# A three-level wavelet convolution on one core: units 3 and 4 finish in the next period, level 2 follows units 1 and 2

**Trace summary.** One profiled execution on the slowest core, in us unless ns is written; L12 is line 12 of the kernel. 1 busy time (PEld: TensorE's weight loads), 2 busy tenths in 40 slices (PEclk: granted clock), 3 DMA queues, 4 the chain that ended last, 5 costly groups with the idle time before them and its releaser, 6 DMA issues.

```text
span 1926.8 us, 92681 instructions
## 1 busy us (share of the span) xinstructions
PE 1790.6 (93%) x41696; PEld 1665.3 (86%) x41696; DVE 1485.9 (77%) x2790; ACT 983.0 (51%) x1520; POOL 962.4 (50%) x966
## 2 busy tenths in 40 slices
PE   0589999999999999999999999999999999999997
PEld 0478889889999998989998989989989898999996
DVE  7387778778888887878787878787868787878864
ACT  6345455545555554545454545455545554555552
POOL 0045454545455554545464545464646464646554
PEclk9999999999999999999999999999999999999998
DMA  7856667666767777676766776767767766677743
GB/s 160 267 144 181 196 189 202 179 200 187 206 192 201 196 197 202 183 208 174 201 187 180 198 201 185 208 180 197 194 187 192 201 190 182 189 203 197 199 128 110
DMA packets 148216, 364.77 MB, mean 189 GB/s; under 512 B 24656, under 2 KB 61520, under 8 KB 147536
## 3 DMA queue, kind: packets, MB, share of 16 engines
q1 hardware_dynamic: 147824, 358.86, 66.8%
HBM read 194.56 MB, written 164.20 MB: 186 GB/s over the span
## 4 chain that ended last, share of the span: by engine, by line
POOL 37%; issue 36%; PE 22%; DMA 2%; ACT 1%; DVE 1%; SPq 0%; DVEq 0%; POOLq 0%
POOL X L325 30%; PE O L683 13%; POOL N L316 8%; PE A L683 4%; PE S L676 3%; PE S L696 1%; ACT EC L365 1%; DMA table<-EC 1%; DMA table<-XHL 1%; PE S L708 0%; DMA TW<-table 0%; DMA out<-X 0%; DVE X L650 0%; POOL XHL L334 0%; SPq L228 0%
## 5 line engine op out<-in xcount | busy, mean ns | idle before, releaser
L683 PE MATMUL O<-TW,XHL 128*128 128x192 f16 (+3 forms) x24192 | 1155.7, 217 | 23.4 <-issue 12.8
L683 PEld LDWEIGHTS O<-TW,XHL 64*128 64x128 f16 (+1 forms) x24192 | 1016.3, 96 | 101.2 <-issue 62.3
L325 POOL TENSOR_TENSOR X<-X,N 112x448 f32<-112x448 f32 x762 | 764.2, 1042 | 7.5
L316 POOL TENSOR_TENSOR N<-N 112x448 f32<-112x448 f32 x192 | 194.6, 1035 | 888.9 <-ACT N L410 888.9
L549 DVE TENSOR_TENSOR XHL<-S,XHL 128x448 f16<-128x448 f32 x672 | 395.1, 619 | 277.1 <-ACT XHL L373 276.7
L373 ACT ACTIVATE XHL<-S 128x448 f16<-128x448 f32 x672 | 334.9, 542 | 421.0 <-PE S L676 314.0
L572 DVE SCALAR_TENSOR_TENSOR X<-O,X 112x896 f32<-112x896 f32 (+2 forms) x480 | 481.9, 1004 | 76.8 <-PE O L683 72.6
L508 DVE BATCH_NORM_STATS2 ST<-X 112x6 f32<-112x448 f32 x768 | 440.5, 615 | 20.9 <-DMA X<-in_x 19.0
L683 PE MATMUL A<-TW,XH 64*128 64x80 f16 (+5 forms) x8256 | 403.5, 199 | 21.6 <-issue 21.6
L397 ACT ACTIVATE XN<-X,NB,RG 112x1024 f32<-112x1024 f32 (+1 forms) x288 | 387.0, 1376 | 1.3 <-DVE SQ L544 1.3
L683 PE MATMUL A<-TW,XL 64*128 64x96 f16 (+6 forms) x4128 | 371.2, 199 | 8.0 <-issue 7.8
(11 more groups left out here) (57 smaller groups left out, 297.0 us busy)
## 6 DMA issues: line engine op xcount, KB each, us to landing
X<-in_x SPq DMA_DIRECT2D x384, 392.0 KB
out<-X SPq DMA_DIRECT2D x384, 392.0 KB
TW<-table SPq DMA_DIRECT2D x384, 72.0 KB, 3.9
TW<-table SPq DMA_DIRECT2D x384, 30.0 KB, 3.5
table<-X SPq DMA_DIRECT2D x1, 2895.0 KB, 24.1
table<-EC SPq DMA_DIRECT2D x1, 2895.0 KB, 35.0
table<-XHL SPq DMA_DIRECT2D x1, 2400.0 KB, 14.3
table<-X SPq DMA_DIRECT2D x1, 579.0 KB, 15.0
```

The lines of the kernel that those rows point to most:

```text
L316: op = nc.gpsimd.tensor_tensor(v, v, n, ALU.add)
L325: op = nc.gpsimd.tensor_tensor(v, v, n, ALU.add)
L683: op = nc.tensor.matmul(bank, lhs, rhs, start=not begun[0], stop=True, skip_group_check=True)
```

**Old kernel.**

- time, median of 3 runs: 1908.8 us (1908.79 to 1924.05)
- the profiled execution: its own time, its span: 1929.63 us, 1926.8 us
- TensorE busy, mean granted clock: 1790.6 us (93%), 0.988
- TensorE weight loads busy: 1665.3 us
- VectorE busy: 1485.9 us (77%)
- ScalarE busy: 983.0 us (51%)
- GpSimd busy: 962.4 us (50%)
- mean DMA rate: 189 GB/s

**Computes.**

```python
def _L0_conv_ref(x, base_w, base_b, base_scale, wconv_w, wscale):
    cur = x
    for i in range(3):
        co = haar2d(cur)                       # ll, lh, hl, hh at half size
        cur = co[:, :, 0]
        flat = dwconv(co.reshape(B, 4 * C, h, w), wconv_w[i]) * wscale[i]
        level_coeffs.append(flat.reshape(B, C, 4, h, w))
    next_ll = zeros
    for i in (2, 1, 0):
        next_ll = ihaar2d(level_coeffs[i].at[:, :, 0].add(next_ll))
    return dwconv(x, base_w) * base_scale + base_b + next_ll

x = x + _L0_conv_ref(group_norm(x, 32 groups), ...)   # 3 channels to a group
```

**Change tried.**

`outer` and `inner` of units 3 and 4 are issued at the start of the next period (`ending`), with `outer_1` between the two `inner` parts; the last period is followed by an `ending` of its own. Level 2, three pieces, stands behind `inner` of unit 2 and is no longer interleaved with units 3 and 4. The transposes follow level 2. VectorE's `final(3)`, `final(4)` move to the next period, and its statistics are cut in other pieces; ScalarE's `n2_out` stands ahead of the `high_t` group.

```diff
+            def ending(ch, begun):
+                outer(ch, 3, begun[3])
+                outer(ch, 4, begun[4])
+                inner(ch, 3, begun[3]).then_inc(o_done, 1)
+                outer_1(ch)
+                inner(ch, 4, begun[4]).then_inc(o_done, 1)
+
-            def period(ch):
+            def period(ch, before):
...
+                if ch > 0:
+                    ending(ch - 1, before)
                 pe.wait_ge(tw_in[ch % 2], (ch // 2 + 1) * (16 * TWN))
...
                 wait(pe, fin, at(UNITS, ch, -1))
                 outer(ch, 0, begun[0])
-                if ch > 0:
-                    outer_1(ch - 1)
                 inner(ch, 0, begun[0])
...
                 inner(ch, 2, begun[2])
-                own(ch, 2, begun[2]).then_inc(o_done, 1)
-                if more:
-                    transposes(ch + 1, 0)
-                    transposes(ch + 1, 1)
-                wait(pe, fin, at(UNITS, ch, 2))
-                own(ch, 3, begun[3])
-                if more:
-                    transposes(ch + 1, 2)
-                    transposes(ch + 1, 3)
-                outer(ch, 3, begun[3])
                 begun2 = [[False], [False]]
                 wait(pe, h2_low, at(1, ch, 1))
                 wait(pe, n1_evac, at(1, ch))
                 side_by_side(level_2(ch, 0, TOP, 0, 0, begun2), level_2(ch, 0, BOTTOM, 1, 32, begun2))
-                inner(ch, 3, begun[3]).then_inc(o_done, 1)
-                wait(pe, fin, at(UNITS, ch, 3))
-                outer(ch, 4, begun[4])
                 top, bottom = side_by_side(level_2(ch, 1, TOP, 0, 16, begun2), level_2(ch, 1, BOTTOM, 1, 48, begun2))
                 top.then_inc(top_done, 1)
                 bottom.then_inc(bottom_done, 1)
-                inner(ch, 4, begun[4])
-                wait(pe, bottom_done, at(6, ch, 6))
+                wait(pe, bottom_done, at(6, ch, 4))
                 for op in level_2(ch, 1, TOP, 1, 16, begun2):
                     pass
                 op.then_inc(l2_done, 1)
                 if more:
+                    transposes(ch + 1, 0)
+                    transposes(ch + 1, 1)
+                own(ch, 2, begun[2]).then_inc(o_done, 1)
+                if more:
+                    transposes(ch + 1, 2)
+                    transposes(ch + 1, 3)
+                wait(pe, fin, at(UNITS, ch, 2))
+                own(ch, 3, begun[3])
+                if more:
                     transposes(ch + 1, 4, group_of(ch) + 1 if fresh else None)
                     transposes(ch + 1, 5)
-                own(ch, 4, begun[4]).then_inc(o_done, 1)
+                wait(pe, fin, at(UNITS, ch, 3))
+                own(ch, 4, begun[4])
```

On VectorE, and `normalise` and `high_t` on ScalarE:

```diff
+                if ch > 0:
+                    final(ch - 1, 3)
+                    final(ch - 1, 4)
+                if ch % GC == 2 and more:
+                    stats_scale(ch + 1, group_of(ch) + 1)
                 if stats:
-                    chan_stats(ch + 4, 0, 4)
+                    chan_stats(ch + 4, 0, 2)
...
-                final(ch, 3)
...
-                final(ch, 4)
...
                     normalise(ch + 1, 0)
+                    normalise(ch + 1, 1)
                 high_2(ch)
                 if more:
-                    normalise(ch + 1, 1)
                     normalise(ch + 1, 2)
-                    for g in range(4):
-                        high_t(ch + 1, g)
                 n2_out(ch)
                 if more:
-                    for g in (4, 5, 6):
+                    for g in range(NG):
                         high_t(ch + 1, g)
```

More of the change, by code:

```diff
@@ L591, in _ @@
                 fresh = ch % GC == 1 and not past_end(ch + 2)
+                if ch > 0:
[3 more added lines that the diff above has]
+                    stats_scale(ch + 1, group_of(ch) + 1)
                 if stats:
-                    chan_stats(ch + 4, 0, 4)
+                    chan_stats(ch + 4, 0, 2)
                 for h in range(2):
                     low_1(ch, h)
+                if stats:
+                    chan_stats(ch + 4, 2, 3)
                 final(ch, 0)
                 if stats:
-                    chan_stats(ch + 4, 4, 6)
+                    chan_stats(ch + 4, 3, 5)
                 low_2(ch)
+                if stats:
+                    chan_stats(ch + 4, 5, 6)
                 final(ch, 1)
                 if stats:
-                    chan_stats(ch + 4, 6, 7)
-                final(ch, 2)
+                    last = chan_stats(ch + 4, 6, 8)
                 if more:
@@ L606, in _ @@
                         low_t(ch + 1, g).then_inc(t_low, 1)
-                if stats:
-                    last = chan_stats(ch + 4, 7, 8)
+                if fresh:
+                    stats_mean(last, group_of(ch) + 1)
+                final(ch, 2)
                 if more:
@@ L611, in _ @@
                         low_t(ch + 1, g).then_inc(t_low, 1)
-                if fresh:
-                    stats_mean(last, group_of(ch) + 1)
-                final(ch, 3)
-                if more:
                     op = low_t(ch + 1, 4)
@@ L632, in _ @@
                     op.then_inc(t_low, 1)
-                    if fresh:
-                        stats_scale(ch + 2, group_of(ch) + 1)
                 if ch == 0:
@@ L638, in _ @@
                     chan_stats(4, 0, 8)
+            final(C - 1, 3)
+            final(C - 1, 4)
             wait(dve, n1_evac, at(1, C - 1, 1))
@@ L750, in inner @@
             def inner(ch, v, begun):
-                wait(pe, top_done, at(6, ch, v + 1))
-                wait(pe, bottom_done, at(6, ch, v + 1))
+                n = v + 1 if v < 3 else v + 2
+                wait(pe, top_done, at(6, ch, n))
+                wait(pe, bottom_done, at(6, ch, n))
                 width = REACH[v][1] - REACH[v][0]
@@ L861, in period @@
                 own_1(ch, range(4, NG), begun1)
+                return begun
             pe.wait_ge(consts_in, 80)
@@ L868, in _ @@
                 transposes(0, g)
+            begun = None
             for ch in range(C):
-                period(ch)
-            outer_1(C - 1)
+                begun = period(ch, begun)
+            ending(C - 1, begun)
 def kernel(x, L0_conv_base_w, L0_conv_base_b, L0_conv_base_scale, L0_conv_wconv_w, L0_conv_wscale):
```

**Effect.** Run time went up by 8.8%.

The changed kernel takes 2082.6 us (median of 4 runs, 2076.43 to 2088.84) against 1909.0 us: ratio 1.0881, 95% interval 1.0832 to 1.093. It is slower by about 174 us, or 1.8 us in each of 96 periods. The profiled execution of the kernel before took 1929.6 us, 20 us over its median, so the two profiles lie only 148 us apart (spans of 2074.6 and 1926.8 us).

What follows compares the result with a forecast made beforehand. The prediction took TensorE to bound the kernel. Three new waits, 0.6 us a period, less 0.16 saved gave at most 0.43 us, 41 us in all; half, 21 us, was added to reach 1930 us, range 1900 to 1952.

Steps and rivals of the forecast that it cites:

- The direction: Whole kernel: forecast slower, with chances 0.51 for slower by over 1%, 0.33 for within 1%, 0.16 for faster by over 1%.
- the three uncovered waits: TensorE: inner(0) for outer(0) and last level-2 piece, about 0.17 us each; outer(0) for final(3), about 0.25; together 0.6.
- No engine with slack can return time, so the change is worth what it does to TensorE's own sequence.: Whole kernel: TensorE, busy 1790.6 of 1926.8 us, bounds it, so only its matmul order was counted.
- The removed stretch of matmuls on halves of the array: TensorE: one of three half-array stretches per period goes, saving 0.16 us a period, 15 us in 96 periods.
- 0.43 us a period as the full sum: TensorE: added waits of 0.6 us less the saved 0.16 cost at most 0.43 us a period, 41 us.
- part of the new waits may overlap: TensorE: new waits may partly fall into its short gaps, in which it waited for nothing shown.
- I take half: Whole kernel: because of that possible overlap, 21 us was forecast in place of at most 41 us.

**Why the prediction was wrong.**

The forecast was 1930 us with a range of 1900 to 1952; the time is 2082.6 us, 174 us above before. The direction and the three uncovered waits were right; two steps failed. The main cause is one that the forecast did not have: a chain of small VectorE operations came to lie under GpSimd's adds and was held by them, which accounts for 84 of the 174 us. The rest is mostly waits of TensorE for its own parts and for final(3), for which the forecast had too little.

- **The step that failed first and cost most: "No engine with slack can return time, so the change is worth what it does to TensorE's own sequence."** An engine with slack cannot return time, but it can take some. The change moves the chain that ends the group statistics (`stats_scale`) to the next period, behind final(3) and final(4), where GpSimd is adding. Four of its one-column operations read two operands from SBUF and then took 0.82 to 0.93 us each in place of 0.16 us, each ending with one of GpSimd's adds. That is 2.9 us more in every third period, ahead of the `low_1` that TensorE's haar_2 waits for. Shown by holding GpSimd's adds until the chain had ended, with the chain left in place: the four fell back to 0.16 us and the ratio from 1.0881 to 1.0363, which is 84 us by the medians (2082.6 to 1998.3). This is the main cause, about half of the loss or somewhat more. A part of it, by estimate at most 27 us, came by way of TensorE's granted clock, which had a mean of 0.981 with the hold and of 0.994 without.

  By the Trainium skill (page "SBUF — State Buffer", section "SBUF: two separate sides"), a VectorE operation with two SBUF inputs and a GpSimd operation that reads SBUF share a port pair under an exclusive lock, held for the whole instruction. The traces agree, in three numbers: 0.82 to 0.93 us in the mean with a GpSimd add running, 0.16 us without, and 0.15 us for a reciprocal of the same chain, with one SBUF operand, that ran wholly inside an add.

- **The removed stretch of matmuls on halves of the array: 0.16 us a period forecast.** The two changes between the whole array and halves that went, at inner(2) and at the third transposes, gave back 0.10 us each in the median (479 to 383 ns both), 0.19 us together. Right in size.

- **The three waits: 0.17, 0.17 and 0.25 us forecast, 0.33, 0.16 and 0.35 us measured.** Outer(0) up to inner(0) went from 373 to 703 ns, the second piece of level 2 from 345 to 505, and inner(4) with the wait for final(3) behind it from 250 to 603. Of this last, 0.26 us went when haar_1 was put there to cover the wait (603 to 346 ns); what stayed, 0.10 us, is as much as a change between halves and the whole array cost above, and haar_1 brings one. The wait of inner(0) for outer(0) was mis-sized by half: the forecast took the length of one matmul and nothing for what comes on top until TensorE goes on. A fourth place was missed: inner(3) follows outer(3) behind only the 12 matmuls of outer(4), which went from 233 to 343 ns. The four come to 0.95 us, less 0.19 us returned 0.76.

- **The second step that failed: 0.43 us a period as the full sum, and "part of the new waits may overlap" the short gaps, "I take half".** The sum of the parts' medians grew by 0.76 us, from 18.31 to 19.07; mean less medians was 0.76 us before and 0.75 us with GpSimd held, so the short gaps stayed as they were and the waits came on top. Even without the hold, then, the forecast of 21 us, or 41 at most, was too low: with GpSimd's adds held the ratio of 1.0363 is 69 us on 1909. The half was a guess that no row bore out. When the waits were covered again, though, only about half of what the medians gave back came back in the time (0.64 us a period, 61 us, against 27 to 30 us), so waits and irregular delays are not independent.

That the uncovered waits cost time, and do not only show where time is lost, follows from a pair of kernels with the adds held and the same work on VectorE and GpSimd: with the waits open the time was 2004.2 us (ratio 1.0467), and with other parts set between a part and the one that waits for it 1973.8 us (1.0283). A first try at the same without moving VectorE's statistics was slower instead, 2019.5 us (1.0477), since TensorE then waited for VectorE's low_2, final(0) and low_1, though VectorE was only 73% busy.

With the adds held and all waits covered, 2.8 per cent or 54 us remain. By the medians of the parts some 45 us of them are regular, the most in the third period of each group, where own(2) with the wait of the third transposes for VectorE's low_t takes 2.13 us in place of 1.50. No run took this away, so how much of the 54 us it makes is not shown.

**What to carry to other kernels.**

When a change moves work of an engine that has slack, ask what runs beside it at the new time and what waits behind it in its queue: a chain of one-column VectorE operations with two SBUF operands costs one GpSimd instruction each when it falls under a run of them. Two parts of which one waits for the other on TensorE need other matmuls between them, here for about a third of a microsecond (0.33 us were lost with none between, 0.11 with 0.23 us of them). Work that is moved to cover one wait is late for whatever waits for it: the first try at covering all three was slower. Compare the median and the mean of each part of a repeated period, and the kinds of period apart: the medians show what every period pays, the rest what only some do.

**What the runs showed of the hardware.**

- The hold is paid per instruction: GpSimd's ten adds of a period follow each other nearly at once, so each of the four VectorE operations waited anew and ended 11 to 17 ns after an add (113.8 us over 32 chains, 20.4 with the adds held back), and GpSimd lost nothing that shows (1.04 us for an add into X before and after).
- A half-array part that waits on a semaphore of the half-array part just ahead of it started 0.33 us later than it would in step (outer(0) to inner(0), 373 to 703 ns); the third piece of level 2, behind the second, started 0.16 us later. The waits view shows 0.17 us of idle time at the first. The rest, by estimate, is the end of the last matmul, which the profile counts as busy: one such matmul shows as 208 ns in the changed kernel. Why the two places differ is open.
- After a wait of some 2 us ahead of haar_2, TensorE's granted clock fell to 1.2 GHz in 12 of 29 periods of the changed kernel; with GpSimd's adds held back, and the wait gone, in none.
